# Layer 1 experts: scatter transfers paced by the matmuls, and two more shared tiles ahead of the routed ones

### What does this kernel compute?

```python
def _mlp(x, w1, w2, w3):
    h = jax.nn.silu(x @ w1.T) * (x @ w3.T)
    return h @ w2.T
...
_, indices = jax.lax.top_k(biased, TOPK)          # 2 of 8 experts for each token
weights = jnp.take_along_axis(original_scores, indices, axis=1)
combine = (jax.nn.one_hot(indices, E, dtype=weights.dtype) * weights[..., None]).sum(axis=1)
y = jnp.zeros_like(xt)
for e in range(E):
    y = y + _mlp(xt, w1[e], w2[e], w3[e]) * combine[:, e:e + 1]
z = _mlp(xt, sw1, sw2, sw3)                        # the shared expert
return (y + z).reshape(shape)
...
x = x + jnp.tanh(g_ffn[1]) * _L1_ffn_ref(_layernorm(x, axis=-1), ...)
```

### What does the change do?

Ten shared tiles ahead of the routed ones become twelve (so four remain behind instead of six). And GpSimd, which issued all scatters in a row, now waits before every second group of tokens, that is before every four transfers, until `h_full` has reached 1.5 times the group's number: 3 for groups 2 and 3, 6 for groups 4 and 5, and 45 for the last two groups, which is the first product of tile 11, the last shared tile ahead of the routed ones.

```diff
-        NA = 10
+        NA = 12
         GROUP = TB * TOP
+        PACE = 3
...
             low(0, 0)
             low(0, 1)
             for i in range(NT):
+                if i and i % 2 == 0:
+
+                    pool.wait_ge(h_full, PACE * i // 2)
                 for c in range(TOP):
                     scatter(i, c)
                 if i in (NT // 4, NT // 2):
```

### What does the profiler show before the change?

How to read it: one execution, slowest core, us unless ns; L and a number is a source line. 1 busy time by engine, 2 the same in 40 slices (tenths; PEclk the granted TensorE clock), 3 DMA queues, 4 the chain that set the end, 5 groups by cost and what they waited for, 6 DMA issues and landing times. The chain is left out here.

```text
span 3327.4 us, 48629 instructions
## 1 busy us (share of the span) xinstructions
PE 3005.9 (90%) x18120; PEld 2444.5 (73%) x18120; DVE 2166.8 (65%) x3837; ACT 1762.0 (53%) x2738; POOL 1371.1 (41%) x1016
## 2 busy tenths in 40 slices
PE   6999999999999999999699579999999646999994
PEld 5888888888888878888599435555554636999984
DVE  5777777777777777766555467777774432666654
ACT  3555555555555455555355258888888112555541
POOL 2111111111111111111244258888877153699975
PEclk9999999999999999999899789999999567999997
DMA  8101010100101001000266343343330141477743
GB/s 260 34 7 33 17 33 10 36 13 17 33 10 36 14 13 33 18 18 4 76 209 218 108 131 109 115 121 115 114 109 21 58 163 65 141 235 233 228 150 116
DMA packets 211511, 288.93 MB, mean 87 GB/s; under 512 B 18403, under 2 KB 154242, under 8 KB 211296
## 3 DMA queue, kind: packets, MB, share of 16 engines
q1 hardware_dynamic: 200800, 257.12, 24.7%
q0 software_dynamic: 10496, 28.92, 2.6%
HBM read 204.38 MB, written 81.53 MB: 86 GB/s over the span
## 5 line engine op out<-in xcount | busy, mean ns | idle before, releaser
L301 POOL TENSOR_TENSOR a_w_stage<-a_w_stage,a_consts 128x256 f32<-128x256 f32 x64 | 39.6, 619 | 1231.0 <-PE a_scores L36 1198.6
L1657 POOL TENSOR_TENSOR c_pT_lo<-c_prob,c_pT_hi 128x1024 fp32r<-128x1024 f32 x192 | 456.3, 2384 | 122.7 <-ACT c_pT_hi L1740 118.7
L387 ACT ACTIVATE a_prob<-a_scores,a_neg_max 128x1024 f32<-128x1024 f32 x256 | 286.2, 1118 | 360.8 <-DVE a_neg_max L485 357.5
L485 DVE TENSOR_REDUCE a_neg_max<-a_scores 128x1 f32<-128x1024 f32 x256 | 309.9, 1211 | 108.5 <-PE a_scores L36 105.7
L380 ACT ACTIVATE a_pT_hi<-a_probT 128x512 fp32r<-128x512 f32 x512 | 279.1, 598 | 186.6 <-PE a_probT L724 186.5
L1851 DVE TENSOR_REDUCE c_neg_max<-c_max 128x2 f32<-128x1024 f32 x248 | 302.3, 1219 | 74.2 <-PE c_max L2067 73.3
L432 DVE TENSOR_TENSOR a_pT_lo<-a_probT,a_pT_hi 128x512 fp32r<-128x512 f32 x512 | 327.3, 680 | 20.9 <-ACT a_pT_hi L380 20.8
L1734 ACT ACTIVATE c_prob<-c_scores 128x1024 f32<-128x1024 f32 x256 | 261.2, 1020 | 70.1 <-PE c_scores L2078 66.3
L724 PE MATMUL a_probT<-k_ident,a_prob 128*128 128x128 f32 x2048 | 268.5, 273 | 17.6 <-DVE a_pT_lo L432 17.6
L34 PE MATMUL m_h<-m_rT_hi,m_w_hi 128*128 128x256 f32 x880 | 258.8, 294 | 19.1 <-issue 10.8
L724 PEld LDWEIGHTS a_probT<-k_ident,a_prob 128*128 128x128 f32 x2048 | 233.3, 141 | 42.8 <-issue 22.7
(11 more groups left out here) (335 smaller groups left out, 8700.9 us busy)
## 6 DMA issues: line engine op xcount, KB each, us to landing
m_w_in<-L_ffn_w_in SPq DMA_DIRECT2D x117, 512.0 KB
e_w_in<-L_ffn_w_in SPq DMA_DIRECT2D x32, 1024.0 KB, 7.2
qk_dram<-c_stage SPq DMA_DIRECT2D x64, 256.0 KB, 3.6
c_q_rows<-qk_dram SPq DMA_DIRECT2D x32, 512.0 KB, 4.8
c_k_rows<-qk_dram SPq DMA_DIRECT2D x32, 512.0 KB, 5.5
rows_in_dram<-a_zero SPq DMA_DIRECT2D x1, 10240.0 KB, 37.5
m_row_in<-rows_in_dram SPq DMA_DIRECT2D x39, 256.0 KB
rows_out_dram<-m_res SPq DMA_DIRECT2D x39, 256.0 KB, 4.3
```

Source lines behind the costliest of these rows:

```text
L387: a(prob[:, qt, :], ps_s[:, qt % 2, :], ACT.Exp, bias=neg_max[:, qt:qt + 1], accum_out=row_sum[:, par, qt:qt + 1]).then_inc(exp_done, 1)
L485: ve.tensor_reduce(neg_max[:, qt:qt + 1], ps_s[:, qt % 2, :], AX.X, ALU.max, negate=True).then_inc(max_done, 1)
L1657: g.tensor_tensor(flat(pT[1][:, kt - 1]), flat(prob[:, kt]), flat(pT[0][:, kt - 1]).bitcast(F32), ALU.subtract).then_inc(lo_pool, 1)
```

### What were the times without the change?

| what | before |
| --- | --- |
| time, median of 3 (lowest to highest) | 3333.93 us (3328.68 to 3334.47) |
| the profiled execution's own time | 3329.25 us |
| its span | 3327.4 us |
| mean granted TensorE clock | 0.948 |
| TensorE busy | 3005.9 us, 90% |
| GpSimd busy | 1371.1 us, 41% |
| 64 scatters on GpSimd (L2448) | 63.4 us busy, mean 990 ns |
| 64 gathers on GpSimd (L2460) | 65.4 us busy, mean 1022 ns |
| first hidden product of the stage starts | at 2693.28 us |

### What did the forecast say?

Prediction: indirect transfers starve TensorE under the scatters; GpSimd's gathers set the end behind the routed tiles. Terms -69 + 13 + 10 + 18 - 9 = -37 us give 3297 us, range 3270 to 3320.

### Did it help?

The edit saved 1.5% of the run time.

The changed kernel took 3282.72 us (median of 6 runs, 3280.42 to 3284.26) against 3330.74 us (also of 6) of the kernel before on the same chip: ratio 0.9854, 95% interval 0.9842 to 0.9867, 48 us faster. The forecast was 3297 us in a range of 3270 to 3320 us. The profiled execution after has a span of 3281.6 us, 45.8 us shorter than the 3327.4 us of before, with the same 48,629 instructions and the same DMA bytes.

The account below looks back on a forecast made before the run.

Parts of the forecast that it names:

- The main cause: Under the 64 scatters: long runs of indirect transfers starve TensorE, 69 us lost; pacing them makes that loss go.
- bursts of four are ridden out: Shared tiles ahead: four transfers, about 5 us, then a pause of nearly 2 us, let TensorE keep its rate.
- The rest of the loss: Around the paced scatters: about 13 us put back for pauses too short and for the crowded start.
- The new wait at the first routed tile: Before tile 12's transposes: the last four transfers, landing and row load take about 11 us, so some 10 us of wait.
- The two tiles and the tail: Two more tiles paid ahead cost 18 us; a gather's shorter wait for an addition at the end returns 9 us.
- The way to end slower: TensorE starves in every burst of four: 16 cycles take 190 us for 170, total about 3350 us; chance of slower 0.06.
- The mechanism named in the prediction: During the scatters: a long run of indirect transfers keeps TensorE's own instructions from arriving; 69 us lost.

### Why was the prediction right, and what it had wrong?

**The main cause.** While GpSimd issues indirect transfers in a long unbroken run, TensorE all but stops issuing, although everything it needs is there. Before the change it issued 190 matmuls in 92 us under 64 scatters, at a mean granted clock of 0.61, where steady tiles get 840 in 100 us at full clock: 69 us lost. With GpSimd made to wait for TensorE's products before every four transfers, it issued 723 in the same 92 us. The wait is what gains: twelve shared tiles ahead without it took 3338.59 us, the wait without them (ten tiles ahead, four transfers per two and a half products in place of three) 3289.41 us, both against 3332.13 us for the kernel before beside them; the two together took 3282.72 us against 3330.74 us.

**That bursts of four are ridden out: right.** The step rested on one observation, that after a pause of 3.1 us in GpSimd's transfers TensorE kept its rate for 7 us of the next run. The same transfers at the same mean pace, but sixteen in a row, took 3316.51 us, against 3282.72 us for the change. Their trace shows full rate for about 10 us of transfers, then 9 matmuls in 5 us. So run length is the quantity, not the mean rate. The pauses of the change were less regular than the prediction had them: of 15 waits 11 held GpSimd up, by 0.9 to 5.5 us. One run of eight transfers, from 2766.84 us, was too long: TensorE's first idle stretch in it ended at 2775.56 us, 8.7 us after its start.

**The rest of the loss, put at 13 us: too high.** In the 92 us the change still loses 92 - 723 / 8.4 = 5.9 us, 7 us less than allowed; this is the term of the sum that was most off. Of the 5.9 us, 1.3 us lie in the first 7 us, at a granted clock of 0.76 (48 matmuls; the kernel before had 45 at 0.77), and 3.1 us from 2775 to 2785 us (58 matmuls where 84 fit), at the end of and behind that run of eight transfers. The gain was forecast as 37 us and is 48 us; around the scatters it was forecast as 69 - 13 - 10 = 46 us and is 53.8 us, which is most of the miss.

**The new wait at the first routed tile, put at 10 us: right.** 8.3 us of wait in the trace. From the start of the last four transfers (2797.39 us) to the transposes that need the rows (2806.29 us) it took 8.9 us, where 11 were counted. In the 35 us from 2785 us, where it lies, TensorE issued 202 matmuls against 281 before, which is 79 / 8.4 = 9.4 us with the half clock behind the wait.

**The two tiles and the tail: right.** Two tiles ahead cost 18 us; the tail from first gather to end went from 115.0 to 105.4 us, 9.6 us, where 9 were forecast. It is in the main the expected cause: GpSimd's waits for VectorE's additions in the tail fell from 23.2 to 14.7 us, and the gather that had waited 10.45 us for one waits no more, since VectorE now does that addition behind the last tile's work and not between two tiles. The two waits ahead of it grew, from 6.61 to 8.70 and from 3.11 to 5.98 us.

**The way to end slower: it did not occur.** It had TensorE starve in every burst of four. "issue" waits, time in which TensorE waited for nothing that the profile shows, fell from 47 us to 1.4 us. Its own sum was also off: the twelve tiles' 912 matmuls would have taken 92 + 722 / 8.4 = 178 us in the kernel before, not 170, and with 10 us for the new wait, 18 us for the tiles and 9 us off the tail its 190 us give about 3330 + 12 + 10 + 18 - 9 = 3361 us, not 3350.

**The mechanism named in the prediction: not shown, and in its plain form contradicted.** It said that the transfers keep TensorE's own instructions from arriving. It was not the rows' bytes in their way: with all 64 indirect transfers issued and 0.04 MB moved, the time stayed (3329.76 us against 3332.13 us), and the same 8.4 MB as plain transfers gave 3260.76 us from SyncE and 3261.43 us from GpSimd, against 3329.04 us. Nor do the trace's own packets of instructions fit. The DMA view of the kernel before shows for 2760 to 2780 us, deep in the starvation, one queue only:

```profile
q0 software_dynamic: 748, 2.08, 25.7%
```

There is no instruction packet in it. In finer steps of that view the packets of the larger of two instruction queues come at about 2720 and 2788 us and none between; TensorE had recovered at 2785.04 us, three microseconds before the second. Over the span that queue moved 2.26 MB in 138 packets, 16 KB each, one for every 263 of TensorE's 36,240 matmuls and weight loads. That it is TensorE's queue is inferred from this count; the profile does not name the engine. The Trainium skill ("Runtime: NRT & Kernel Launch", section Instruction fetch mechanics) says that each engine is refilled in blocks of 16 KiB, 256 instructions, and that TensorE holds several such blocks; the size agrees with the trace. By that rule, and if the queue is TensorE's, it still held instructions while it stood still.

ScalarE was held up as well. Its timeline before:

```profile
2757.24 0.41 ACT L2508 ACTIVATE m_hT_hi<-m_g 128x256 fp32r<-128x256 f32 x1
2764.76 0.60 ACT L2496 ACTIVATE m_rT_hi<-m_t 128x512 fp32r<-128x512 f32 x1 [7.11 <-remote]
```

The second line needs only TensorE's transposes, done by 2745.3 us, yet it starts after 7.11 us in which the engine was idle. What the indirect form does to several engines at once, whether it is their instruction streams, their semaphores or something that both pass through, no run here tells apart. It stays open. One trait of it is in the traces: while it was starved, TensorE started matmuls on a grid of 0.70 us. From 2766.84 us in the kernel before, the steps from one start to the next are 2.10, 1.40, 2.10, 2.80, 1.41, 2.79, 2.10, 2.10 and 1.40 us. With no rows moved the last four are 2.10, 2.80, 2.10 and 1.41 us.

### What carries over to other kernels?

Look for "issue" gaps on TensorE and a fallen clock wherever GpSimd issues indirect transfers back to back, even where those transfers seem free because other work covers them: here more work to cover them (two tiles) gained nothing alone (3338.59 us against 3332.13 us). Issue them in short bursts, tied by a semaphore to the progress of the engine that they disturb, so that the pause grows when that engine lags; here four with about 2 us between them were ridden out, a run of eight lost about 3 us and runs of sixteen were not ridden out. Then look what the last burst delays (here 8.3 us at the first routed tile), and use plain transfers where the addresses are known: in the 127 us in which 64 indirect ones left TensorE 471 matmuls, it issued 1021 with 64 plain ones from GpSimd and 1049 with plain ones from SyncE. The changed kernel has the same trouble left in its tail, where the gathers are not paced:

```profile
3190.00:3200.00 10.00, 4.58 (x16) 3.56 (x17) 1.11 (x4) 1.38 (x4) 4.84 (x6) 0.56 0.30 82
```

16 matmuls in 10 us, where 84 fit. What a pace would be worth there was not tried.

### What did the runs show of the hardware that was not expected?

- 64 indirect transfers that moved 0.04 MB held TensorE up as much as 64 that moved 8.4 MB: 196 and 190 matmuls in 92 us.
- The effect is delayed at both ends. In a burst of sixteen without a break TensorE's first idle stretch ended 10.1 us after the first transfer (2816.53 and 2806.46 us). In an earlier burst of sixteen the last idle stretch ended at 2753.89 us, 2.4 us after the last transfer; before the change TensorE recovered at 2785.04 us, 4.6 us after the last scatter ended.
- Starved matmuls start on a grid of 0.70 us, whether the transfers move rows or not.
- DMA engines at a share of 1.01 with 357 GB/s of plain transfers took nothing from TensorE: 170 matmuls in 20 us, the full rate.
- An indirect transfer of 128 rows took GpSimd 1.28 us with its gap, a plain one 0.53 us (16.01 us for 30). The Trainium skill ("DMA: Bandwidth & Descriptors", section SWDGE vs HWDGE vs iDMA) says that GpSimd's cores write the descriptors of both kinds; the runs show that for the other engines the two kinds are far from alike.
